# Two transforms as products in 64-column halves, with a fourth bank for the inverse and a new order of its operations

### What does this kernel compute?

```python
h = layer_norm(x @ fc0_w + fc0_b)                 # 16 images per core, 64x64 points, 32 channels
for i in range(4):
    x_ft = rfft2(h)                               # of which 12 x 12 modes at either end are kept
    out_ft[:, :, :12, :12]  = einsum('bixy,ioxy->boxy', x_ft[:, :, :12, :12],  w1[i])
    out_ft[:, :, -12:, :12] = einsum('bixy,ioxy->boxy', x_ft[:, :, -12:, :12], w2[i])
    h = irfft2(out_ft) + einsum('bchw,oc->bohw', h, conv_w[i]) + conv_b[i]
    h = layer_norm(h)
    if i < 3: h = gelu(h)
h = gelu(h @ fc1_w + fc1_b); h = gelu(h @ fc2_w + fc2_b); h = h @ fc3_w + fc3_b
# then a token transformer: windowed attention, experts, linear attention, experts
```

### What was edited?

1. `forward_y` and `forward_w` issue each product as two matmuls, with 64 of the 128 weight columns each, into 64 of the 128 partitions of the bank.
2. The inverse's last fill goes to bank 7 and no longer waits for fill 1 to be taken; the variances, which had banks 6 and 7, use bank 6 alone.
3. On ACT, GELU and the f16 copy of a chunk are apart, with `spec_y_high` or the inverse's last fill between or ahead of them; DVE's order answers to it.
4. On SP, the first half of each transposing pair waits for the high part alone, the fourth pair goes after the next slot's first scale load, and the factors are stored one step later, ahead of that step's scale load.
5. POOL's centring of the mixing weights is spread otherwise over the steps.

```diff
+    def half_products(out, left, right):
+        for n, (a, b) in enumerate(PASSES):
+            for r in (slice(0, 64), slice(64, 128)):
+                mm = nc.tensor.matmul(out[r], left(a)[:, r], right(b), start=(n == 0), stop=(n == 2))
+        return mm
...
-    var_ps = [bank[6][:, 0:VARS], bank[7][:, 0:VARS]]
+    var_ps = bank[6][:, 0:VARS]
+    half_ps = (bank[2], bank[3], bank[2], bank[7])
...
-    TURN_AT = {4: 0, 5: 1, 6: 2, 7: 3}
+    TURN_AT = {4: 0, 5: 1, 6: 2}
...
+    TAKE_Y_AT = {2: (0, 1), 3: (2, 3)}
-    INVERSE_AT = {(5, 1): (0,), (6, 0): (1,), (6, 1): (2,), (7, 0): (3,)}
+    INVERSE_AT = {(5, 1): (0,), (6, 0): (1,), (6, 1): (2, 3)}
+    TAKE_INVERSE_AT, LAST_TAKE_AT = {5: (0,), 6: (1, 2)}, {6: (0, 1, 2, 3)}
+    TAKE_INVERSE_FIRST_AT = {7: (3,)}
-    STORE_AT = {1: 0, HALF_NCH + 1: 1}
+    STORE_AT = {2: 0, HALF_NCH + 2: 1}
+    CENTER_AT = ((), (0, 1, 2), (3, 4, 5), (6,))
...
         def turn(g, f):
-            sp.wait_ge(s["h_ready"], NCH * g + 2 * f + 2)
             if g > 0:
                 sp.wait_ge(s["fy_done"], A_FILLS * g)
-            for e in range(2):
+            for e, name in enumerate(("h_high", "h_ready")):
+                sp.wait_ge(s[name], NCH * g + 2 * f + 2)
...
+                if t == 0 and has_forward(g - 1):      # after load_scale, which now follows store_rstd
+                    turn(g - 1, T_FILLS - 1)
...
         def inverse_w(g, f):
-            if f >= 2:
-                pe.wait_ge(s["inv_half"], D_FILLS * gd + f - 1)
+            if f == 2:
+                pe.wait_ge(s["inv_half"], D_FILLS * gd + 1)
...
-                mm = product(inv_ps[f % 2][0:SK * QI, j * 256:(j + 1) * 256],
+                mm = product(half_ps[f][0:SK * QI, j * 256:(j + 1) * 256],
...
         def add_var(g, t):
-            if n == 0 and g > 0:
-                pe.wait_ge(s["var_read"], 2 * g + half - 1)
+            if n == 0 and 2 * g + half > 0:
+                pe.wait_ge(s["var_read"], 2 * g + half)
...
         def forward_y(g, f):
-                mm = product(turn_ps[f % 2][:, j * 2 * SK:(j + 1) * 2 * SK],
+                mm = half_products(turn_ps[f % 2][:, j * 2 * SK:(j + 1) * 2 * SK],
...
         def forward_w(g):
-                    mm = product(inv_ps[f][:, j * 2 * RK:(j + 1) * 2 * RK],
+                    mm = half_products(inv_ps[f][:, j * 2 * RK:(j + 1) * 2 * RK],
...
         def mix(g, n, half):
-            if (n, half) == (1, 0) and has_inverse(g + 3):
-                pe.wait_ge(s["inv_half"], D_FILLS * (g + 3 - nq + 1))
...
         # ACT's loop; DVE's takes (half_low, spec_y_low) at the same steps
+                for f in first_takes(g, t):
+                    half_high(g + 2, f)
                 if g >= 0:
-                    gelu_high(g, t)
+                    gelu(g, t)
+                if t in TAKE_Y_AT and has_forward(g - 1):
+                    spec_y_high(g - 1, TAKE_Y_AT[t][0])
+                if g >= 0:
+                    high_h(g, t)
                 if following:
                     square(g + 1, t)
...
+                if t in TAKE_Y_AT and has_forward(g - 1):
+                    spec_y_high(g - 1, TAKE_Y_AT[t][1])
...
+                for f in takes(g, t):
+                    half_high(g + 2, f)
```

More of the change, by code:

```diff
@@ L259, in has_forward, with takes, first_takes @@
         return 0 <= g < FORWARD
+    def takes(g, t):
+        return (TAKE_INVERSE_AT if g <= FORWARD else LAST_TAKE_AT).get(t, ()) if has_inverse(g + 2) else ()
+    def first_takes(g, t):
+        return TAKE_INVERSE_FIRST_AT.get(t, ()) if g <= FORWARD and has_inverse(g + 2) else ()
     def inverses(g, t, late):
@@ L413, in sp_program @@
             for t in range(NCH):
-                if 0 <= NCH * g + t + AHEAD < NCH * SLOTS:
-                    load_scale(NCH * g + t + AHEAD)
                 if t in STORE_AT:
@@ L419, in sp_program @@
                         store_rstd(of, half)
+                if 0 <= NCH * g + t + AHEAD < NCH * SLOTS:
+                    load_scale(NCH * g + t + AHEAD)
+                if t == 0 and has_forward(g - 1):
+                    turn(g - 1, T_FILLS - 1)
                 if t == MODES_AT and has_forward(g - 2):
@@ L479, in add_var @@
                     c = (t % SQ) * CHUNK + j * 2 * VARS + x * VARS
-                    mm = nc.tensor.matmul(var_ps[half][CH * j:CH * (j + 1), :],
+                    mm = nc.tensor.matmul(var_ps[CH * j:CH * (j + 1), :],
                                           mean_sel[:, CH - WQ - row:2 * CH - WQ - row], squares[:, c:c + VARS],
@@ L534, in forward_y @@
             for j in range(8):
-                mm = product(turn_ps[f % 2][:, j * 2 * SK:(j + 1) * 2 * SK],
-                             lambda e: rv[:, e, :, 8 * f + j],
-                             lambda e: fwd_y[:, e * 2 * SK:(e + 1) * 2 * SK])
+                mm = half_products(turn_ps[f % 2][:, j * 2 * SK:(j + 1) * 2 * SK],
+                                   lambda e: rv[:, e, :, 8 * f + j],
+                                   lambda e: fwd_y[:, e * 2 * SK:(e + 1) * 2 * SK])
             mm.then_inc(s["fy_done"], 1)
@@ L548, in forward_w @@
                 for j, k in enumerate(ks):
-                    mm = product(inv_ps[f][:, j * 2 * RK:(j + 1) * 2 * RK],
-                                 lambda e: yv[:, e, k, :],
-                                 lambda e: fwd_w[:, e * 2 * RK:(e + 1) * 2 * RK])
+                    mm = half_products(inv_ps[f][:, j * 2 * RK:(j + 1) * 2 * RK],
+                                       lambda e: yv[:, e, k, :],
+                                       lambda e: fwd_w[:, e * 2 * RK:(e + 1) * 2 * RK])
                 mm.then_inc(s["fw_done"], 1)
@@ L709, in half_high @@
             act.wait_ge(s["inv_half_ps"], D_FILLS * (g - nq) + f + 1)
-            act.activation(half_view(g, 0, f), inv_ps[f % 2][0:SK * QI, :].rearrange(
+            act.activation(half_view(g, 0, f), half_ps[f][0:SK * QI, :].rearrange(
                 "p (e x j) -> p e x j", e=2, x=WQ * 4), ACT.Copy).then_inc(s["inv_half_high"], 1)
@@ L720, in square, with gelu @@
                            ).then_inc(s["square_ready"], 1)
-        def gelu_high(g, t):
-            P, i = divmod(g, nq)
+        def gelu(g, t):
+            P = g // nq
             if (g, t) == (0, 0):
@@ L731, in gelu_high, with high_h @@
                            ).then_inc(s["gelu_done"], 1)
+        def high_h(g, t):
             act.wait_ge(s["gelu_done"], 8 * g + t + 1)
-            act.activation(hidden[i][:, t * CHUNK:(t + 1) * CHUNK], chunk, ACT.Copy
+            act.activation(hidden[g % nq][:, t * CHUNK:(t + 1) * CHUNK], dev_chunk(g, t), ACT.Copy
                            ).then_inc(s["h_high"], 1)
@@ L811, in act_program @@
                     take_mix(g - 2, 0)
-                if has_forward(g - 1) and t == 2:
-                    spec_y_high(g - 1, 0)
-                if has_forward(g - 2) and not has_last_modes(g - 2) and t == 2:
                     take_mix(g - 2, 1)
+                if t in TAKE_Y_AT and has_forward(g - 1):
+                    spec_y_high(g - 1, TAKE_Y_AT[t][1])
                 if has_forward(g - 1):
[L817 to L821, removed]
                     if t == FORWARD_W_AT:
@@ L826, in act_program @@
                         take_variants(g - 1, VARY_AT[t])
-                for late in range(2):
-                    for f in inverses(g, t, late):
-                        half_high(g + 2, f)
+                for f in takes(g, t):
+                    half_high(g + 2, f)
                 if g > FORWARD:
@@ L848, in root_op @@
                     dve.wait_ge(s["rstd_ready"], n)
-                dve.tensor_scalar(var_eps[:], var_ps[half], EPS, None, ALU.add).then_inc(s["var_read"], 1)
+                dve.tensor_scalar(var_eps[:], var_ps, EPS, None, ALU.add).then_inc(s["var_read"], 1)
                 return
@@ L861, in half_low @@
             dve.wait_ge(s["inv_half_high"], D_FILLS * (g - nq) + f + 1)
-            dve.tensor_tensor(half_view(g, 1, f), inv_ps[f % 2][0:SK * QI, :].rearrange(
+            dve.tensor_tensor(half_view(g, 1, f), half_ps[f][0:SK * QI, :].rearrange(
                 "p (e x j) -> p e x j", e=2, x=WQ * 4), half_view(g, 0, f), ALU.subtract
@@ L1001, in dve_program @@
             for t in range(NCH):
-                if t == FORWARD_W_AT and has_forward(g - 1):
-                    spec_y_low(g - 1, 3)
+                for f in first_takes(g, t):
+                    half_low(g + 2, f)
                 if g >= 0:
@@ L1009, in dve_program @@
                     root_ops(g, t, range(2))
+                if t in TAKE_Y_AT and has_forward(g - 1):
+                    spec_y_low(g - 1, TAKE_Y_AT[t][0])
                 if has_forward(g - 2) and not has_last_modes(g - 2) and t == 2:
                     mix_low(g - 2, 0)
-                if has_forward(g - 1) and t == 2:
-                    spec_y_low(g - 1, 0)
-                if has_forward(g - 2) and not has_last_modes(g - 2) and t == 2:
```

(13 more changed lines are left out.)

### What did one profiled run look like?

The page is one execution under the profiler, slowest core; times in us unless marked ns, Lnnn a source line. Parts: engine busy times, 40 slices in busy tenths (PEclk is TensorE's granted clock), DMA queues, the critical chain, the costliest instruction groups (busy, mean ns, idle before and its releaser), DMA issues.

```text
span 1183.2 us, 31065 instructions; the slowest of 8 cores (1174.3 to 1183.2 us)
## 1 busy us (share of the span) xinstructions
PE 917.2 (78%) x12953; PEld 592.3 (50%) x12953; DVE 575.4 (49%) x1083; ACT 637.5 (54%) x1118; POOL 496.0 (42%) x737
## 2 busy tenths in 40 slices
PE   5347897887888788888898888888894692975837
PEld 2124565675667566766676663332121352444724
DVE  4345554654556465556654652233103467446357
ACT  2245665664666566556665668788982521532220
POOL 3984367643568543687343532233200610320010
PEclk9556688996989899989888988999986555555558
DMA  6368787668776778876667744544422000000000
GB/s 159 81 122 133 169 155 153 129 119 177 126 172 125 129 142 161 183 147 125 135 121 145 127 119 123 126 105 114 125 49 63 7 1 1 1 1 1 1 0 10
DMA packets 216320, 120.67 MB, mean 102 GB/s; under 512 B 183586, under 2 KB 184914, under 8 KB 216180
## 3 DMA queue, kind: packets, MB, share of 16 engines
q1 hardware_dynamic: 216180, 118.68, 48.7%
HBM read 61.60 MB, written 10.89 MB: 61 GB/s over the span
## 4 chain that ended last, share of the span: by engine, by line
PE 37%; DVE 17%; ACT 17%; issue 9%; POOL 7%; SPq 6%; DMA 6%; ACTq 0%; DVEq 0%; POOLq 0%
PE bank L203 15%; ACT dev L729 4%; SPq L371 4%; ACT rows L786 4%; DVE dev L880 3%; PE bank L619 2%; POOL hidden L1099 2%; DMA scale<-rstd_dram 2%; ACT squares L718 2%; PE bank L1314 2%; DVE half_inv L862 2%; PE bank L581 2%; PE bank L606 2%; PE bank L480 2%; ACT half_inv L710 1%
## 5 line engine op out<-in xcount | busy, mean ns | idle before, releaser
L1099 POOL TENSOR_TENSOR hidden<-dev,hidden 128x512 f16<-128x512 f32 x160 | 189.8, 1186 | 359.0 <-ACT hidden L733 359.0
L729 ACT ACTIVATE dev<-dev,shift,gain 128x512 f32<-128x512 f32 x160 | 130.5, 816 | 220.5 <-DVE dev L880 220.5
L872 DVE TENSOR_SCALAR dev<-bank,bias 128x512 f32<-128x512 f32 x160 | 119.6, 748 | 158.7 <-PE bank L203 158.1
L880 DVE TENSOR_TENSOR dev<-dev,scale 128x512 f32<-128x512 f32 x160 | 129.1, 808 | 125.1 <-DMA scale<-rstd_dram 124.4
L718 ACT ACTIVATE squares<-dev 128x512 f32<-128x512 f32 x160 | 99.4, 621 | 76.4 <-DVE dev L872 75.8
L203 PE MATMUL bank<-inv_y,half_inv 104*128 104x256 f16 x768 | 120.4, 299 | 23.2 <-DVE half_inv L862 23.2
L203 PE MATMUL bank<-fwd_y,rows 128*128 128x52 f16 x1536 | 108.1, 230 | 34.0 <-DVE spec_y L884 20.1
L203 PEld LDWEIGHTS bank<-inv_y,half_inv 104*128 104x128 f16 x768 | 98.7, 149 | 65.9 <-DVE half_inv L862 30.4
L203 PE MATMUL bank<-hidden,conv_w 128*128 128x512 f16 x384 | 120.3, 427 | 1.1 <-issue 1.1
L203 PEld LDWEIGHTS bank<-fwd_y,rows 128*128 128x128 f16 x1536 | 100.8, 167 | 40.8 <-DVE spec_y L884 21.8
L480 PE MATMUL bank<-squares,mean_sel 128*32 128x64 f32 x2560 | 79.3, 249 | 40.0 <-ACT squares L718 37.1
(11 more groups left out here) (264 smaller groups left out, 1545.8 us busy)
## 6 DMA issues: line engine op xcount, KB each, us to landing
scale<-rstd_dram SPq DMA_DIRECT2D x160, 256.0 KB, 3.9
mix_w<-in_mix_w SPq DMA_DIRECT2D x16, 624.0 KB, 6.2
mix_w<-hidden SPq DMA_DIRECT2D x132, 64.0 KB, 2.0
rstd_dram<-rstd SPq DMA_DIRECT2D x160, 32.0 KB
spec_dram<-stage SPq DMA_DIRECT2D x32, 156.0 KB, 3.6
mixed<-spec_dram SPq DMA_DIRECT2D x16, 312.0 KB, 3.3
variants<-hidden SPq DMA_DIRECT2D x60, 64.0 KB, 2.0
rows<-hidden SPq DMA_TRANSPOSE x128
```

The source lines that it names most:

```text
L729: act.activation(chunk, chunk, ACT.Gelu if 1 <= P < LAYERS else ACT.Identity, bias=shift[:, P:P + 1], scale=gain[:, P:P + 1]).then_inc(s[" ...
L872: dve.tensor_scalar(dev_chunk(g, t), conv_bank(g, t)[:], 1 / W_SCALE, bias[:, P:P + 1], ALU.mult, ALU.add).then_inc(s["dev_ready"], 1)
L880: dve.tensor_tensor(d, d, scale[n % SCALES][:], ALU.mult).then_inc(s["normed"], 1)
L1099: pool.tensor_tensor(state[:, QCOLS + t * CHUNK:QCOLS + (t + 1) * CHUNK], dev_chunk(g, t), state[:, t * CHUNK:(t + 1) * CHUNK], ALU.subtra ...
```

### How fast was the old version?

| what | before |
|---|---|
| median of 3 runs, us | 1188.33 (1184.24 to 1188.44) |
| profiled execution, us | 1185.07 |
| its span on the slowest core, us | 1183.2 |
| spans of the eight cores, us | 1174.3 to 1183.2 |
| busy us of the slowest core: PE / PEld | 917.2 / 592.3 |
| busy us: DVE / ACT / POOL | 575.4 / 637.5 / 496.0 |
| mean share of the 16 DMA engines in queue 1 | 48.7% |
| chain that ended last: PE / DVE / ACT / issue / POOL / SPq / DMA | 37 / 17 / 17 / 9 / 7 / 6 / 6% |

### Did it help?

Slower: a run takes 9.6% more time than it did.

| what | before | after |
|---|---|---|
| median, us | 1186.28 (4 runs) | 1300.14 (4 runs, 1294.98 to 1307.22) |
| ratio, 95% interval | | 1.0964 (1.0905 to 1.1023) |
| span on the slowest core (profiled execution), us | 1183.2 | 1297.0 |
| PE / PEld busy, us | 917.2 / 592.3 | 1071.3 / 719.8 |
| mean granted clock of the eight cores (profiled execution) | 0.79 to 0.82 | 0.72 to 0.76 |

The kernel became 9.6% slower. Ratios leave out runs in which the cores of one die took longer at a lower granted clock, so they can differ a little from the quotient of the medians. DVE and ACT are busy for nearly the same time as before (583.1 and 644.6 us), and POOL for 481.6; TensorE's matmuls grew by 154 us. The page after: shares of the chain that ended last by engine and line, then the costliest groups of TensorE.

What follows compares the result with a forecast made beforehand. TensorE was taken as fullest engine, though not alone on the path; 32 us from halves and about 18 us from the fourth bank made 50 us, half reaching the end: 1188 - 25 = 1163 us, range 1132 to 1190.

Steps and rivals of the forecast that it cites:

- That TensorE is the fullest engine of the steady stretch: Steady stretch: TensorE busy 137.07 of 160 us, the rest its waits for DVE; PE has 37% of the chain.
- That the weight load fills nearly all of a forward product: Forward transform over y: the weight load takes 66 ns of a product's 70 ns.
- That a pair of halves costs 50 to 58 ns: Both forward transforms: 15 ns less for each of 1536 + 624 products, 32 us of PE saved.
- That the clock stays where it was: Steady stretch: granted clock read as 0.91, with no term for a change in it.
- the way named for the other side: Halves don't overlap, loads keep a fixed part: 80 ns a pair, adding 26 us, 1205 us; slower had chance 0.1.
- That the fourth bank and the earlier takes shorten TensorE's waits: Inverse's last fill loses its 1.12 us wait, about 18 us in 16 slots; 1.79 and 1.66 us waits shorten a little.
- That half of what TensorE saves reaches the end: Whole kernel: of 50 us of PE half reaches the end, as ACT, DVE and scale loads hold the slot too.

### Why was the prediction wrong?

**The cause of the result.** The change made the kernel 9.6% slower (1186.28 to 1300.14 us), and splitting each product of the forward transforms into two 64-column halves did it alone. With whole products put back into the changed kernel it took 1161.72 us, ratio 0.978 to before; with the halves alone put into the kernel before it took 1314.08 us, ratio 1.106. A pair of halves holds TensorE 118 to 120 ns where a whole product held it 65 to 70; 2160 products make 255.7 us of forward transforms against 145.6, which is 110 us more.

**Why a pair costs that.** A product here has 48 or 52 moving columns and takes new weights, so the weight load sets its price. The columns of these weights lie 64 and 26 bytes apart in SBUF. Series of such products were run by themselves, with all else equal. Their times are those of loads that go column by column in each part, with the parts side by side: 64 adjacent columns 33 ns, so 0.5 ns each; 8 bytes apart about 1 ns each; 16 bytes apart and more 1.7 to 1.9 ns each (a pair 116 to 122 ns; one half alone 112; 96 columns in one piece 164; 32 columns 59). Only 128 columns in one f16 load are quicker, 64 ns when spaced and 26 ns when adjacent, like four runs of 32 side by side. So a split into two parts changes four runs of 32 into two of 64, and nearly doubles the load. With the weights of both transforms read from adjacent columns and the halves kept, the kernel took 1168.82 us, ratio 0.986 to before: the loss was gone. The Trainium skill, "TensorE: Matmul & The Clock Gate", section "Weight-path perf modes", says that a load of exactly 128 weights that are not FP32 is split by the compiler into four chunks of 32 columns read in parallel. The Trainium skill, "TensorEngine Tiling (Array Packing)", section "Restrictions and Gotchas", says that column tiling excludes this Fast Weight Load. The 64 ns of 128 spaced columns against the 164 ns of 96 agrees with the first, and the 116 ns of a pair of halves with both. The Trainium skill, "SBUF — State Buffer", section "Door 1: The DMA port swizzle", has cachelines of 16 bytes that a read must hit at least twice for full bandwidth. The step from 17 over 31 to 61 ns per half at 4, 8 and 16 bytes, flat at 32, agrees with the line of 16 bytes; but 8 bytes apart, at two hits a line, a half took 31 ns and not 17, and there the measurement decides.

**The second cost, the clock.** The mean granted clock of the steady stretch fell from 0.91 to 0.74, and the convolution, the inverse over y and the variance sums took 138.4, 142.2 and 83.8 us where with whole products they took 117.5, 118.8 and 77.5. That is 50.6 us more, as more of them ran at 1.2 GHz; three products of the convolution took 1.46 us at that level and 0.81 at 2.4 GHz. That this is a cost of its own was shown by issuing every forward product whole but twice: 23.0 us more in forward products than the halves, and yet 1276.75 us, 23 us faster, at a granted clock of 0.93. The 110 and 51 us make 161, and 138 of them lie between the kernel with whole products and the changed one (1161.72 and 1300.14 us); TensorE's idle time took up part, being 262.8 us in the one and 225.7 in the other. What lowers the clock isn't settled: by themselves spaced whole products lowered it as spaced halves did, while it stayed high with spaced quarters, which ran with stops, and mostly high with the whole products issued twice, which are spaced too.

**Step by step.**
- That TensorE is the fullest engine of the steady stretch: right. With 154 us added to it, its share of the chain that ended last went from 37 to 61%.
- That the weight load fills nearly all of a forward product: right.
- That a pair of halves costs 50 to 58 ns, since the mixing's products in four parts cost 50 ns for 128 columns: this step failed, by a factor of two. The mixing's weights are 32 adjacent f32 columns per part; those of the forward transforms are 64 spaced f16 columns per part, and as 128 in one piece they had a quicker kind of load, which the split gave up. That loads of one part run beside work in another was true (34 ns for an adjacent pair, 33 for one half alone). The term was -32 us of TensorE and measured +110.
- That the clock stays where it was: the 0.91 was read, but no term was given to its change, nor has the way named for the other side one. It fell to 0.74, which cost TensorE 51 us more.
- That the fourth bank and the earlier takes shorten TensorE's waits: right for the waits that it named. With whole products those for `half_inv` ahead of the inverses went from 38.2 to 1.3 us and those for `spec_y` from 20.1 to none. But others grew, ahead of the mixing and of the variance sums (for `squares`), and all of TensorE's idle time fell only from 266.0 to 262.8 us. The kernel gained 25 to 28 us by the order and the bank, where half of an 18 us term had been put down; the direction was right, but that it came by the waits named isn't shown.
- That half of what TensorE saves reaches the end: it missed in both directions. With adjacent columns TensorE's busy time was 39 us below that of spaced whole products, its idle time 36 us above, and the kernel took 1168.82 us, not less than 1161.72. Of added time most reached the end: 138 of 161 us.
- The way named for the other side (a fixed part in each half's load, 80 ns a pair, 1205 us) pointed the right way, with a quarter of the added time (26 us where it was 110) and another mechanism. Its sum doesn't come out either: 1188 + 26 is 1214. It had a tenth of the chance; the price of the mixing stood for any split, although the mixing differs in number, spacing and type of columns.

### What carries over to other kernels?

Where a product has few moving columns, cost a split of the array by its weight loads: columns per part, times what a column costs at its distance in memory; and compare that with the whole load: 128 spaced f16 columns cost 64 ns here, little more than one part of 32 (59 ns). A price read from one group holds for another only if the layout of the weights is the same, and the rows show count and type but not the distance. Laying weight columns next to each other cut a whole load from 64 to 26 ns in the series, more than any split did; yet before paying for it, look whether TensorE's waits would take up the gain, as they did with adjacent halves in this kernel.

### What did the runs show of the hardware?

- A spaced load costs the same at either clock level: 48 halves of the changed kernel took 2.85 us in a stretch at 0.50 and 2.84 us in one at 1.00.
- The granted clock fell to 0.50 with TensorE busy all the time, in series of spaced products of 128 as well as of 64 columns (0.50 from 105 to 108 and from 133 to 136 us); after the series of spaced halves, 18 products of 512 columns took 6.69 us, and 4.04 to 4.06 where the clock had stayed high. With one adjacent half after another (33 ns each) it stayed at 1.00, and so it did with spaced quarters (17 ns each, with stops).
- Very short products meet a limit of issue: adjacent quarters ran at 9 ns for 246 of them, and then TensorE stood for 2.1 to 2.5 us ahead of each further 128.
